# A deformable sampling stage on Trainium2: two taps per gather in the short last tile of an image

## The diff under test

In the short last tile (64 pixels) a gather takes two taps: the even tap on partitions 0 to 63 and the odd one on partitions 64 to 127. Its three groups have two, two and one gathers. VectorE's preparation copies the row numbers and the fractions of that tile to two small tensors laid out for this; the upper half of the partitions computes the same 64 pixels again, for which ScalarE copies their offsets a second time. The interpolation and the transposes of that tile run once per gather, and one ScalarE copy per group splits the result into taps of 64 columns. Counts in the ring's semaphores follow the number of gathers.

```diff
+HALF = TP // 2
+PAIRED = ((0, 1), (2, 3), (4,))
...
+        frac_two = sb("frac_two", [TP, 2, 5, 2])
+        idx_two = sb("idx_two", [TP, 2, 5], I32)
...
-        rows_in = lambda t: LAST if t == TILES - 1 else TP
+        halved = lambda t: t == TILES - 1
+        taps_of = lambda t, g: PAIRED[g] if halved(t) else range(3 * g, 3 * g + 3)
+        rows_of = lambda t, tap: HALF if halved(t) and tap == 4 else TP
...
# gpsimd
-                            for k in range(3):
+                            for k, tap in enumerate(taps_of(t, g)):
+                                rows = slice(0, rows_of(t, tap))
                                 pool.indirect_dma_start(out=got[rows, slot, k, :], out_offset=None, in_=tables[j][:, :],
-                                                        in_offset=bass.IndirectOffsetOnAxis(ap=idx[rows, j, t, 3 * g + k:3 * g + k + 1], axis=0)).then_inc(s_got[slot], 16)
+                                                        in_offset=bass.IndirectOffsetOnAxis(ap=cells[rows, tap:tap + 1], axis=0)).then_inc(s_got[slot], 16)
...
# vector, prepare
+                dve.tensor_copy(idx_two[low, j, :], idx[low, j, t, 0:9:2]).then_inc(S["halved"], 1)
+                dve.tensor_copy(idx_two[high, j, 0:4], idx[high, j, t, 1:9:2]).then_inc(S["halved"], 1)
+                dve.tensor_copy(frac_two[low, j, :, :], frac[low, j, 0:9:2, t, :]).then_inc(S["halved"], 1)
+                dve.tensor_copy(frac_two[high, j, 0:4, :], frac[high, j, 1:9:2, t, :]).then_inc(S["halved"], 1)
+                dve.wait_ge(S["halved"], 4 * i + 4)
...
# vector, lerp (both steps alike); tensor, turn_group
-                for k in range(3):
+                for k, tap in enumerate(taps_of(t, g)):
+                    rows = slice(0, rows_of(t, tap))
...
# scalar, copy_rows
+                if c == NCK - 1:
+                    last = act.activation(off_rows[:, HW:HW + HALF], p_misc[:, CPX - HALF:CPX], ACT.Copy)
...
# scalar, copy_samples
+                if halved(t):
+                    k0, k1 = 4 * g, min(4 * g + 4, 9)
+                    to, src = samp[:, side, k0:k1, 0:HALF], turn[:, 0:(k1 - k0) * HALF].rearrange("c (k p) -> c k p", p=HALF)
```

More of the change, by code:

```diff
@@ L124, in sample_phase @@
         p_off = p_misc[:, 0:6 * TILES]
-        names = ("const zero padded diff celled cellc rows rowsc offs prep mixed lerped turned copied conv y chain issue turnstile "
+        names = ("const zero padded diff celled cellc rows rowsc offs prep halved mixed lerped turned copied conv y chain issue turnstile "
                  "stats small m1 m2 root gn relu turn turnc prod prodc l1 relu1 l2 val cut shrunk pr px re im peaks peak stored neg").split()
@@ L187, in ring @@
             n = (j * TILES + t) * GROUPS + g
-            return n % NG, q * (2 * TILES * GROUPS // NG) + n // NG
+            slot = n % NG
+            short = 16 * (3 - len(PAIRED[slot % GROUPS]))
+            halved_at = ((slot // GROUPS + 1) * TILES - 1) * GROUPS + slot % GROUPS
+            return slot, q * (48 * (2 * TILES * GROUPS // NG) - short) + 48 * (n // NG + 1) - (short if n >= halved_at else 0)
         def dest(name, g0, m):
@@ L265, in period @@
                     for t in range(TILES):
-                        rows = slice(0, rows_in(t))
+                        cells = idx_two[:, j] if halved(t) else idx[:, j, t]
                         for g in range(GROUPS):
-                            slot, use = ring(q, j, t, g)
+                            slot, landed = ring(q, j, t, g)
                             pool.wait_ge(S["lerped"], at(group(p, t, g) - NG + 1))
                             pool.sem_inc(S["turnstile"], 1)
-                            for k in range(3):
+                            for k, tap in enumerate(taps_of(t, g)):
+                                rows = slice(0, rows_of(t, tap))
                                 pool.indirect_dma_start(out=got[rows, slot, k, :], out_offset=None, in_=tables[j][:, :],
-                                                        in_offset=bass.IndirectOffsetOnAxis(ap=idx[rows, j, t, 3 * g + k:3 * g + k + 1], axis=0)).then_inc(s_got[slot], 16)
+                                                        in_offset=bass.IndirectOffsetOnAxis(ap=cells[rows, tap:tap + 1], axis=0)).then_inc(s_got[slot], 16)
             over_periods(pool, period)
@@ L328, in prepare @@
                 assert n[0] == PREP
+                t = TILES - 1
+                low, high = slice(0, HALF), slice(HALF, TP)
+                dve.tensor_copy(idx_two[low, j, :], idx[low, j, t, 0:9:2]).then_inc(S["halved"], 1)
[3 more added lines that the diff above has]
+                dve.wait_ge(S["halved"], 4 * i + 4)
                 dve.sem_inc(S["prep"], 1)
@@ L332, in lerp @@
                 n = group(p, t, g)
-                rows = slice(0, rows_in(t))
-                slot, use = ring(q, j, t, g)
-                dve.wait_ge(s_got[slot], 48 * use + 48)
+                slot, landed = ring(q, j, t, g)
+                parts = (lambda tap: frac_two[0:rows_of(t, tap), j, tap, :]) if halved(t) else (lambda tap: frac[:, j, tap, t, :])
+                dve.wait_ge(s_got[slot], landed)
                 dve.wait_ge(S["turned"], at(n - GROUPS + 1))
                 dve.sem_inc(S["issue"], 1)
-                for k in range(3):
-                    last = dve.scalar_tensor_tensor(out=got[rows, slot, k, 0:2 * C], in0=got[rows, slot, k, 2 * C:4 * C], scalar=frac[rows, j, 3 * g + k, t, 0:1],
+                for k, tap in enumerate(taps_of(t, g)):
+                    rows = slice(0, rows_of(t, tap))
+                    last = dve.scalar_tensor_tensor(out=got[rows, slot, k, 0:2 * C], in0=got[rows, slot, k, 2 * C:4 * C], scalar=parts(tap)[:, 0:1],
                                                     in1=got[rows, slot, k, 0:2 * C], op0=ALU.mult, op1=ALU.add)
@@ L342, in lerp @@
                 dve.wait_ge(S["mixed"], n + 1)
-                for k in range(3):
-                    last = dve.scalar_tensor_tensor(out=smp[rows, g, k, :], in0=got[rows, slot, k, C:2 * C], scalar=frac[rows, j, 3 * g + k, t, 1:2],
+                for k, tap in enumerate(taps_of(t, g)):
+                    rows = slice(0, rows_of(t, tap))
+                    last = dve.scalar_tensor_tensor(out=smp[rows, g, k, :], in0=got[rows, slot, k, C:2 * C], scalar=parts(tap)[:, 1:2],
                                                     in1=got[rows, slot, k, 0:C], op0=ALU.mult, op1=ALU.add)
@@ L504, in turn_group @@
                 n = group(p, t, g)
-                m = rows_in(t)
                 pe.wait_ge(S["lerped"], at(n + 1))
@@ L508, in turn_group @@
                 pe.sem_inc(S["issue"], 1)
-                for k in range(3):
+                for k, tap in enumerate(taps_of(t, g)):
+                    m = rows_of(t, tap)
                     last = pe.transpose(p_turn[(j + t + g) % 2][:, k * TP:k * TP + m], smp[0:m, g, k, :], ident[0:m, 0:m])
@@ L645, in copy_rows @@
                 act.wait_ge(S["rows"], at(NCK * i + c + 1))
-                act.activation(off_rows[:, c * CPX:(c + 1) * CPX], p_misc[:, 0:CPX], ACT.Copy).then_inc(S["rowsc"], 1)
+                last = act.activation(off_rows[:, c * CPX:(c + 1) * CPX], p_misc[:, 0:CPX], ACT.Copy)
+                if c == NCK - 1:
+                    last = act.activation(off_rows[:, HW:HW + HALF], p_misc[:, CPX - HALF:CPX], ACT.Copy)
+                last.then_inc(S["rowsc"], 1)
             def copy_cells(i, u):
@@ L657, in copy_samples @@
                     act.wait_ge(S["conv"], at(CHUNKS * p + t // CHUNK - 1))
-                act.activation(samp[:, (j + t // CHUNK) % 2, 3 * g:3 * g + 3, t % CHUNK * TP:t % CHUNK * TP + m],
-                               p_turn[(j + t + g) % 2][:, 0:3 * TP].rearrange("c (k p) -> c k p", k=3)[:, :, 0:m], ACT.Copy).then_inc(S["copied"], 1)
+                side, turn = (j + t // CHUNK) % 2, p_turn[(j + t + g) % 2]
+                if halved(t):
+                    k0, k1 = 4 * g, min(4 * g + 4, 9)
+                    to, src = samp[:, side, k0:k1, 0:HALF], turn[:, 0:(k1 - k0) * HALF].rearrange("c (k p) -> c k p", p=HALF)
+                else:
+                    to, src = samp[:, side, 3 * g:3 * g + 3, t % CHUNK * TP:(t % CHUNK + 1) * TP], turn[:, 0:3 * TP].rearrange("c (k p) -> c k p", k=3)
+                act.activation(to, src, ACT.Copy).then_inc(S["copied"], 1)
             def result(p, j, c, width, held):
@@ L756, in pixel_bases @@
     import numpy as np
-    n = np.minimum(np.arange(TILES * TP), HW - 1).reshape(TILES, TP).T
+    n = np.arange(TILES * TP)
+    n = np.where(n < HW, n, n - HALF).reshape(TILES, TP).T
     return np.stack([n // W + 1, n % W + 1], 2).astype(np.float32)
```

## What the kernel has to compute

```python
for yy, xx, w in corners:             # the four neighbours of a tap's position
    valid = ((yy >= 0) & (yy <= H - 1) & (xx >= 0) & (xx <= W - 1)).astype(x.dtype)
    yi = jnp.clip(yy, 0, H - 1).astype(jnp.int32)
    xi = jnp.clip(xx, 0, W - 1).astype(jnp.int32)
    idx = (yi * W + xi).reshape(N, 1, H * W)
    g = jnp.take_along_axis(xf, idx, axis=2).reshape(N, C, H, W)
    out = out + g * (w * valid)[:, None]
```

## The kernel as it stood

| what | before |
|---|---|
| median of 3 runs | 10608.41 us (10594.52 to 10612.95) |
| the profiled execution | 10611.57 us, span 10609.9 us |
| busy share of the span: TensorE, VectorE, ScalarE, GpSimd | 77%, 71%, 39%, 45% |
| gathers (line 272) | 3600, 3621.8 us busy, mean 1006 ns |
| software DMA queue | 285,696 packets, 950.77 MB |

### One profiled run, no edit

How to read it: one execution, slowest core, us unless ns; L and a number is a source line. 1 busy time by engine, 2 the same in 40 slices (tenths; PEclk the granted TensorE clock), 3 DMA queues, 4 the chain that set the end, 5 groups by cost and what they waited for, 6 DMA issues and landing times. The chain is left out here.

```text
span 10609.9 us, 190556 instructions
## 1 busy us (share of the span) xinstructions
PE 8157.2 (77%) x50816; PEld 4900.1 (46%) x50816; DVE 7523.5 (71%) x17479; ACT 4101.9 (39%) x9487; POOL 4809.6 (45%) x6769
## 2 busy tenths in 40 slices
PE   8888888888888888885577777777777777766783
PEld 4444444444444444442455555555555555554331
DVE  7776667777666677773677777777777777765664
ACT  4444444544444444542222333232323233222445
POOL 2222222222222222223777777777777777773000
PEclk9999999999999999997788888888888888877986
DMA  0000000000000000004777777777777777773205
GB/s 17 13 14 14 13 13 14 11 4 14 14 14 14 13 14 14 1 8 136 231 235 238 239 241 231 235 238 235 236 235 235 233 243 240 228 219 119 73 0 194
DMA packets 374890, 1254.48 MB, mean 118 GB/s; under 512 B 70424, under 2 KB 71960, under 8 KB 359448
## 3 DMA queue, kind: packets, MB, share of 16 engines
q0 software_dynamic: 285696, 950.77, 30.4%
q1 hardware_dynamic: 85640, 265.63, 6.6%
q10 hardware_dynamic: 2448, 25.69, 0.6%
HBM read 1055.68 MB, written 186.12 MB: 117 GB/s over the span
## 5 line engine op out<-in xcount | busy, mean ns | idle before, releaser
L272 POOL DMA_INDIRECT sa_got<-scratch_table,sa_idx x3600 | 3621.8, 1006 | 1198.8 <-issue 1022.0
L914 POOL COPY at_kvsel<-at_kv 128x128 f32 x3136 | 1162.8, 372 | 3580.9 <-issue 3237.0
L339 DVE SCALAR_TENSOR_TENSOR sa_got<-sa_got,sa_frac 128x256 f32<-128x256 f32 (+1 forms) x3600 | 1528.8, 479 | 956.5 <-DMA sa_got<-scratch_table,sa_idx 868.3
L510 PE MATMUL sa_p_turn<-sa_ident,sa_smp 128*128 128x128 f32 (+1 forms) x3600 | 730.7, 322 | 1117.9 <-DVE sa_smp L344 1109.9
L658 ACT ACTIVATE sa_samp<-sa_p_turn 128x384 f32<-128x384 f32 (+1 forms) x1200 | 580.7, 487 | 2070.1 <-PE sa_p_turn L510 2065.8
L1229 DVE SCALAR_TENSOR_TENSOR at_oimg<-at_vpad,at_taps,at_oimg (+1 forms) x1584 | 1090.8, 689 | 114.2 <-DVE at_oimg L1217 67.6
L510 PEld LDWEIGHTS sa_p_turn<-sa_ident,sa_smp 128*128 128x128 f32 (+1 forms) x3600 | 486.4, 166 | 1341.3 <-issue 1322.6
L344 DVE SCALAR_TENSOR_TENSOR sa_smp<-sa_got,sa_frac 128x128 f32<-128x128 f32 (+1 forms) x3600 | 1054.8, 348 | 42.6
L518 PE MATMUL sa_p_conv<-sa_samp,sa_wdcn 128*128 128x256 f32 x3744 | 981.0, 414 | 9.4 <-ACT sa_img L667 9.4
L1373 ACT ACTIVATE at_probT<-at_bank 128x512 f32<-128x512 f32 x784 | 468.2, 597 | 1073.6 <-PE at_bank L994 1073.6
L1016 PE MATMUL at_bank<-at_vpad,at_diag 128*128 (+1 forms) x2016 | 865.0, 543 | 0.0
(11 more groups left out here) (232 smaller groups left out, 13530.5 us busy)
## 6 DMA issues: line engine op xcount, KB each, us to landing
scratch_table<-sa_trow SPq DMA_DIRECT2D x416, 256.0 KB
sa_got<-scratch_table,sa_idx POOLq DMA_INDIRECT x3600, 3.8
at_flat<-in_x SPq DMA_DIRECT2D x16, 1568.0 KB, 10.1
scratch_after<-at_oimg SPq DMA_DIRECT2D x16, 1568.0 KB, 6.8
sa_shared<-scratch_after SPq DMA_DIRECT2D x16, 1568.0 KB, 9.8
sa_xin<-scratch_after SPq DMA_DIRECT2D x64, 392.0 KB, 6.0
scratch_after<-sa_img ACTq DMA_DIRECT2D x16, 1568.0 KB, 7.5
qu_xin<-scratch_after SPq DMA_DIRECT2D x16, 1568.0 KB, 6.5
```

The costliest lines, as they stand in the source:

```text
L272: pool.indirect_dma_start(out=got[rows, slot, k, :], out_offset=None, in_=tables[j][:, :], in_offset=bass.IndirectOffsetOnAxis(ap=idx[rows ...
L339: last = dve.scalar_tensor_tensor(out=got[rows, slot, k, 0:2 * C], in0=got[rows, slot, k, 2 * C:4 * C], scalar=frac[rows, j, 3 * g + k, t, ...
L510: last = pe.transpose(p_turn[(j + t + g) % 2][:, k * TP:k * TP + m], smp[0:m, g, k, :], ident[0:m, 0:m])
L914: copy = pool.tensor_copy(kvsel[:, buf(odd, v), :, k, :], kv[:, bass.ds(src, 1), :, :].rearrange("c o t p -> c (o t) p"))
```

## Forecast, written ahead of the run

GpSimd's gathers were taken to bound the sampling stage: 10608 us, less 81 us for four gathers fewer in each of 16 images, plus 4 us of losses, gives about 10531 us, range 10512 to 10568.

## Timing with the edit

Run time went down by 0.73%.

The kernel after takes 10525.88 us (median of 4 runs, 10517.58 to 10543.52), against 10607.56 us before (median of 4 runs, 10594.52 to 10612.95): 81.7 us less, a ratio of 0.9927 with a 95% interval of 0.991 to 0.9944. The profiled execution of after is the longest of its four, with a span of 10541.9 us, so the two traces differ by 68.0 us only. The interval of the ratio stands for 59 to 95 us less.

The account below looks back on a forecast made before the run.

Parts of the forecast that it names:

- four gathers fewer an image: Sampling stage on GpSimd: four of 225 gathers go per image, 5.1 us an image, 81 us in 16 images.
- 4 us of losses: Added to the forecast: up to 1 us for the first image's copies, perhaps 3 us for lag in the last tile.
- GpSimd sets the pace: Sampling stage: gathers never wait for a free buffer, longest wait 0.3 us; 3600 in 4718 us, 1.31 us each.
- The gather's price: GpSimd, first image's last tile: hardly depends on rows; nine half-height gathers 11.4 us, nine full 11.45; 1.27 us per gather saved.
- The four small copies: VectorE, off GpSimd's path: under 0.2 us each, tiles ahead of their use except for the first image.
- The 1 us for the first image: First image, where the added VectorE copies do not come tiles ahead of use: up to 1 us added.
- The 3 us allowed for TensorE and VectorE falling behind: Last tile shrinks from 11.4 to about 6.4 us, ring holds 14 gathers rather than 18: lag worked off, perhaps 3 us lost.
- The rival: Sampling stage bound by transfer engines, 77% busy: same bytes, no gain, 10625 us; no chance of its own (0.09 within 0.2%).

## Looking back

### Why the prediction was right

The main cause is the number of gathers on GpSimd. In the sampling stage GpSimd issues them back to back, and one costs nearly the same for 64 rows as for 128. With the short tile's gathers alone put back to nine, and everything else of the change kept, the kernel took 10607.39 us, as before the change (10603.81 us on the same chip, ratio 1.0002, interval 0.9992 to 1.0011). With the interpolation steps and transposes alone put back, it took 10526.06 us, as after (ratio 0.993). The change issues 64 gathers fewer in 16 images and took 81.7 us off, 1.28 us for each.

The forecast was 10608 - 81 + 4, about 10531 us, from 10512 to 10568: four gathers fewer an image on the engine that sets the pace, and 4 us of losses beside it. Measured were 10525.88 us. Point by point:

- That GpSimd sets the pace held. In both traces no gather in the stage waited over 0.3 us, also where VectorE is named as the releaser: that 0.3 us follows every gather, whoever is named. The gathers' durations (0.946 us in the median) and the gap of 0.30 us add up to the stage.
- The gather's price was read as 1.27 us with little regard to its rows, from the first image, whose nine short gathers took as long as the nine full ones behind them. The sum of 4 gathers x 1.27 us x 16 images = 81 us met the measured 81.7 us, closer than either number is known: the interval of the measured gain is 59 to 95 us, so that they agree within 1 us is partly luck. More finely, a short gather is 0.90 us and a full one 0.946 us. Nine short ones with their gaps are 10.8 us, and four full ones with one short are 6.2 us, which alone would give 74 us; longer gathers that fall among the nine make up the rest, as in the first image, where three of the nine took 1.03 to 1.14 us. In the mean of all images the short tile's gathers, without gaps, fell from 8.56 to 4.78 us; with four gaps of 0.30 us fewer that makes 5.0 us an image, or 80 us.
  The three longer ones of the first image, in the trace before (start in us, length in us):

```profile
5218.68 1.14 POOL L272 DMA_INDIRECT sa_got<-scratch_table,sa_idx  x1 [0.31 <-issue]
...
5225.00 1.03 POOL L272 DMA_INDIRECT sa_got<-scratch_table,sa_idx  x1 [0.30 <-issue]
5226.34 1.05 POOL L272 DMA_INDIRECT sa_got<-scratch_table,sa_idx  x1 [0.30 <-issue]
```

- The four small copies of row numbers and fractions that the change adds cost VectorE 0.155 to 0.169 us each, under the 0.2 us set for them, and did not show in the time: the first gather began 2.1 us earlier, not later. The 1 us for the first image was within what is seen to vary, since the first gather began between 4911 and 4935 us in five kernels.
- The 3 us allowed for TensorE and VectorE falling behind in the shorter tile weren't needed: in the kernel after GpSimd never waited for a buffer, even where the ring of six buffers holds 14 gathers in place of 18. Whether they fell behind at all is open. Between 5000 and 9400 us VectorE's waits for the transposes rose from 27.5 to 48.9 us and for the convolution's last result (the statistics' input) from 5.8 to 32.3 us, but with the nine gathers put back, so with the tile as long as before, they were 52.9 and 27.9 us. The shorter tile is not what made them rise.
- The rival, transfer engines at 77% busy that bind the stage, is refuted. With every gather cut to half its rows, and the rest of each tile left out, their share fell to 48%, the kernel became 78 us shorter and the stage 93 us, where a stage bound by them should have become over 800 us shorter. The kernel with the nine gathers put back moves the same rows as the one with five and took 81.3 us more than the one with the steps and transposes put back (10607.39 against 10526.06 us), which says the same.

What the prediction passed over is the variation. Executions of one kernel lie up to 27 us apart (10591 to 10618 us in ten runs), a third of the effect. Part of that is in the stage itself: the kernel after and the one with doubled steps issue the same 3536 gathers, in 4643.7 and 4623.1 us. The difference goes with how many gathers lasted over 1.5 us, 103 and 68. The traces of before and after thus differ by 68.0 us where the medians differ by 81.7 us, and the kernel after loses 8.4 us behind the last gather, where five kernels lie between 957 and 969 us and no cause was found in the change.

### What to carry to other kernels

Where gathers follow each other on GpSimd with one fixed gap and no longer wait, and one of 64 rows takes nearly as long as one of 128, their number is the budget. Fill each one to all partitions, and count gathers saved, not bytes. A busy share of 0.77 on the transfer engines beside it did not mean that they bound anything; a run that halves the bytes at the same number of instructions tells that apart. Steps that a change spares on an engine that waits for the slowest one were worth nothing here: 58 us of VectorE's steps (119 against 61 us) came back without moving the end.

### What the runs showed of the hardware that was not expected

A gather's time goes with what VectorE does beside it. Not all gathers take 0.95 us. In the kernel after, 103 of 3536 lasted over 1.5 us, up to 2.3 us, and all 103 overlapped one of three kinds of VectorE's steps from on-chip memory to on-chip memory: the group norm (line 401), the table's differences (lines 306 to 309) or the Fourier layer's shrinkage (lines 420 to 428). One place in that kernel's timeline, VectorE first and then GpSimd:

```profile
5261.23 0.47 DVE L306 TENSOR_TENSOR sa_dif_x<-sa_cell 128x314 f32<-128x314 f32 x1
5261.62 0.41 DVE L307 TENSOR_TENSOR sa_dif_y<-sa_cell 128x256 f32<-128x256 f32 x1
5261.96 0.41 DVE L309 TENSOR_TENSOR sa_dif_xy<-sa_dif_x 128x256 f32<-128x256 f32 x1
5262.29 1.97 DVE L401 SCALAR_TENSOR_TENSOR sa_img<-sa_img,sa_stat,sa_xin 128x784 f32<-128x784 f32 x2
```

```profile
5260.72 0.95 POOL L286 DMA_INDIRECT sa_got<-scratch_table,sa_idx  x1 [0.30 <-issue]
5261.97 1.22 POOL L286 DMA_INDIRECT sa_got<-scratch_table,sa_idx  x1 [0.30 <-issue]
5263.49 1.59 POOL L286 DMA_INDIRECT sa_got<-scratch_table,sa_idx  x1 [0.30 <-issue]
5265.38 0.95 POOL L286 DMA_INDIRECT sa_got<-scratch_table,sa_idx  x1 [0.30 <-issue]
```

The two gathers that run beside the norm steps (the last line of the first list, two steps) take 1.22 and 1.59 us, the ones before and behind them 0.95 us. Sorted by what VectorE does in a gather's first 0.9 us, the 3536 gathers of the kernel after have these means:

| VectorE meanwhile | gathers | mean us | over 1.5 us |
|---|---|---|---|
| nothing | 444 | 0.946 | 0 |
| interpolation steps alone | 1869 | 0.996 | 0 |
| norm, differences or shrinkage | 473 | 1.205 | 103 |
| anything else | 750 | 0.955 | 0 |

In the kernel with half-height gathers the order is the same, 0.896, 0.970, 1.141 and 0.931 us, at 48% instead of 78% busy transfer engines, so the surplus goes with VectorE's work and not with the transfers. No run took these steps away, so that they are the cause is not shown. The Trainium skill, page "SBUF — State Buffer", section "SBUF: two separate sides", says that VectorE and GpSimd share a pair of ports, which one of them takes for a whole instruction, and that a VectorE instruction with two inputs in SBUF can take it against a GpSimd instruction that reads SBUF. The table fits that in part: the slow class has two such inputs in most of its steps, but so do the interpolation steps, beside which a gather is 0.05 us longer in the mean and 1.23 us long at most. So do the steps that follow the shrinkage (lines 432 and 433), up to 0.63 us long: 29 gathers began beside them alone, and none took over 0.95 us. Neither two such inputs nor a step's length alone tells which gathers grow, and which property does was not tried. All surplus over 0.946 us makes about 223 us of this stage, nearly three times what the change brought.

The Trainium skill, page "DMA: Bandwidth & Descriptors", section "Anatomy of one DMA — SWDGE (gpsimd) path", calls the time to generate descriptors small and variable. How much of a gather's time on GpSimd is that work no trace here shows. But the whole of it is not small in this kernel, where it bounds a stage: 0.90 us at 64 rows and 0.946 us at 128, and 0.30 us to the next.
